# Twenty of 128 sums of turned states by ScalarE's scaled copy and GpSimd's addition, in chunks that are written out

## What was changed

In steps s of 6 and more (BY_POOL), the sum of the last block of positions, b = 3, is no longer one instruction of DVE. ACT copies the turned bank into one of two SBUF buffers (part_sum), scaled by C (at unit n + 7), and POOL adds the copy to yT (at unit n + 11). That is 10 of 64 sums per group, 20 of 128 per chunk. PE waits for ACT's copy before it fills that bank again. Room for the buffers comes from x1, which now lies in xwi; the load of a chunk's own rows therefore moves from unit 12 to 52. th has two buffers; ACT's chains of three or four instructions are cut into pieces at successive units; the product for dt, B and C uses bank_d in place of a bank_a; several entries of the lists of units move; and the loops over chunks are written out.

```diff
+BY_POOL = 6
+COPIES = 2
+COPY_LAG = 7
+SUM_LAG = 11
+
+
+def by_pool(n):
+    return n % TB == TB - 1 and n // TB % NS >= BY_POOL
+
+
+POOL_PER = sum(by_pool(n) for n in range(UNITS))
+DVE_PER = UNITS - POOL_PER
+assert POOL_PER % COPIES == 0
+
+
+def order_of(n):
+
+    return sum(by_pool(m) == by_pool(n) for m in range(n + 1))
+
+
...
-Z_HIGH_AT = [94, 108, 112, 114]
-SKIP_AT = [[78, 86, 110, 117], [14, 21, 32, 42]]
-DBC_AT = [87, 88, 89, 90, 91, 91, 92, 93]
-C_AT = 98
-DT_LOW_AT = [100, 102, 104, 106]
...
+Z_HIGH_AT = [86, 94, 96, 98]
+SKIP_AT = [[78, 85, 110, 117], [14, 21, 32, 42]]
+DBC_AT = [90, 90, 91, 91, 92, 92, 93, 94]
+C_AT = 101
+DT_LOW_AT = [102, 105, 108, 111]
...
-X1_AT = [60, 61, 62, 115, 116, 117]
+X1_AT = [60, 61, 62, 122, 123, 124]
...
-OWN_AT = 12
+OWN_AT = 52
...
-        x1 = sb("x1", TB, C)
...
-        th = sb("th", T)
+        th = sb("th", 2, T)
+        part_sum = sb("part_sum", COPIES, T)
...
-        xj, xws, xnT = xin, x1, xwi
+        x1 = xwi
+        xj, xws, xnT = xin, xo[:, 1], xwi
...
                             sp.wait_ge(a_full, a_use(k, "xln", FT - 1))
+                            sp.wait_ge(xo_ready, (k + 2) * TB)
                             load_own(k + 2)
...
+            sp.wait_ge(xo_ready, TB)
             load_own(1)
...
-            with sp.Fori(1, NCH - 2) as k:
+            for k in range(1, NCH - 2):
                 chunk(k)
...
-                nc.gpsimd.tensor_tensor(dst, dst, th[:], ALU.mult).then_inc(silu_done, 1)
+                nc.gpsimd.tensor_tensor(dst, dst, th[:, use % 2, :], ALU.mult).then_inc(silu_done, 1)
 
...
+
+            def add_copy(k, n):
+
+                g, s, b, i = n // (NS * TB), n // TB % NS, n % TB, k * POOL_PER + order_of(n)
+                if s == BY_POOL:
+                    pool.wait_ge(t_free, k * DVE_PER + order_of(n - TB))
+                pool.wait_ge(copied, i)
+                pool.wait_ge(summed, i - 1 + COPIES)
+                nc.gpsimd.tensor_tensor(yT[:, g, b, :], yT[:, g, b, :], part_sum[:, order_of(n) % COPIES, :],
+                                        ALU.add).then_inc(summed, 1)
...
+                            n = x - SUM_LAG
+                            if n >= 0 and by_pool(n):
+                                add_copy(k, n)
+                            elif n < 0 and not first and by_pool(n + UNITS):
+                                add_copy(k - 1, n + UNITS)
...
-            with pool.Fori(1, NCH - 1) as k:
+            for k in range(1, NCH - 1):
                 chunk(k)
             chunk(NCH - 1, last=True)
+            for n in range(UNITS - SUM_LAG, UNITS):
+                if by_pool(n):
+                    add_copy(NCH - 1, n)
 
         @block.scalar
...
+            def halves(dst, bias, use):
 
                 src = take()
-                if not first:
-                    act.wait_ge(silu_done, use - 1)
-                nc.scalar.activation(th[:], src[:], ACT.Tanh, bias=bias, scale=0.5).then_inc(act_self, 1)
-                v = me.next()
+                if use > 2:
+                    act.wait_ge(silu_done, use - 2)
+                held["use"] = use
+                nc.scalar.activation(th[:, use % 2, :], src[:], ACT.Tanh, bias=bias, scale=0.5).then_inc(act_self, 1)
+                held["tanh"] = me.next()
                 nc.scalar.activation(dst, src[:], ACT.Identity, bias=bias, scale=0.5).then_inc(a_free, 1)
-                act.wait_ge(act_self, v)
-                nc.scalar.activation(th[:], th[:], ACT.Copy, bias=1.0).then_inc(tanh_ready, 1)
-
-            def conv_out(i, use, first=False):
-                halves(u[:, i, :], convb[:, i:i + 1], use, first)
-
-            def dbc_out(k):
-                src = take()
+
+            def one_more():
+                act.wait_ge(act_self, held["tanh"])
+                nc.scalar.activation(th[:, held["use"] % 2, :], th[:, held["use"] % 2, :], ACT.Copy, bias=1.0).then_inc(tanh_ready, 1)
+
+            def conv_out(i, use):
+                halves(u[:, i, :], convb[:, i:i + 1], use)
+
+            def dbc_out(k, use):
+                act.wait_ge(d_full, use + 1)
                 act.wait_ge(b_stored, (k + 1) * 16)
-                nc.scalar.activation(dbc[0:E, :], src[0:E, :], ACT.Copy).then_inc(a_free, 1)
-                wait_taken()
+                nc.scalar.activation(dbc[0:E, :], bank_d[0][0:E, :], ACT.Copy).then_inc(d_free, 1)
+                act.wait_ge(d_free, use + D_BANKS)
                 act.dma_start(b_dram[bass.ds(k, 1)].rearrange("o s t -> (o s) t"), dbc[R:R + NS, :]).then_inc(b_stored, 16)
...
             def softplus_terms(i):
-
                 src = take()
                 nc.scalar.activation(du[:, i, :], src[:], ACT.Abs, bias=bdt[:, i:i + 1]).then_inc(act_self, 1)
-                v = me.next()
+                held["abs"] = me.next()
                 nc.scalar.activation(delta[:, i, :], src[:], ACT.Relu, bias=bdt[:, i:i + 1]).then_inc(a_free, 1)
-                act.wait_ge(act_self, v)
+
+            def softplus_log(i):
+                act.wait_ge(act_self, held["abs"])
                 nc.scalar.activation(du[:, i, :], du[:, i, :], ACT.Exp, scale=-1.0).then_inc(act_self, 1)
                 act.wait_ge(act_self, me.next())
...
+                s, b, i = n // TB % NS, n % TB, k * POOL_PER + order_of(n)
+                act.wait_ge(t_full, k * UNITS + n + 1 + TB)
+                act.wait_ge(summed, i)
+                nc.scalar.activation(part_sum[:, order_of(n) % COPIES, :], bank_t[b % T_BANKS][:], ACT.Copy,
+                                     scale=ccol[:, bass.ds((k % 2) * TB + b, 1), s]).then_inc(copied, 1)
+
             def save_state(k, g, s):
 
...
                 y = x - ACT_LAG
+                n = x - COPY_LAG
+                if n >= 0 and by_pool(n):
+                    copy_of(k, n)
+                elif n < 0 and not first and by_pool(n + UNITS):
+                    copy_of(k - 1, n + UNITS)
                 if y in DT_HIGH_AT:
                     if y == DT_HIGH_AT[0]:
-                        log_tables()
                         act.wait_ge(drive_ready, k * UNITS + DRIVE_FREE)
                     softplus_terms(G + DT_HIGH_AT.index(y))
-                    if y == DT_HIGH_AT[-1]:
-                        tanh_tables()
+                if y - 1 in DT_HIGH_AT:
+                    softplus_log(G + DT_HIGH_AT.index(y - 1))
+                if y - 2 == DT_HIGH_AT[-1]:
+                    tanh_tables()
+                if y - 2 in Z_LOW_AT + Z_HIGH_AT or y - 1 in CONV_AT and not last:
+                    one_more()
                 if y - 1 in Z_LOW_AT:
                     if y - 1 == Z_LOW_AT[0] and not first:
...
                         act.wait_ge(drive_ready, k * UNITS + NS * G + DRIVE_FREE)
                     softplus_terms(DT_LOW_AT.index(y))
-                    if y == DT_LOW_AT[-1]:
-                        tanh_tables()
+                if y - 1 in DT_LOW_AT:
+                    softplus_log(DT_LOW_AT.index(y - 1))
 
             def chunk(k, first=False, last=False, pre=True):
...
             chunk(0, first=True)
-            with act.Fori(1, NCH - 2) as k:
-                a.enter(k - 1)
-                me.enter(k - 1)
+            for k in range(1, NCH - 2):
                 chunk(k)
...
-                    mm.then_inc(a_full, 1)
+                    mm.then_inc(d_full, 1)
 
...
                 nc.tensor.matmul(dst[:], wdt[:, i * P:(i + 1) * P], dbc[:], start=True, stop=True).then_inc(a_full, 1)
+
+            def wait_left(k, n):
+
+                k, n = (k, n) if n >= 0 else (k - 1, n + UNITS)
+                if by_pool(n):
+                    pe.wait_ge(copied, k * POOL_PER + order_of(n))
+                else:
+                    pe.wait_ge(t_free, k * DVE_PER + order_of(n))
 
             def turn_h(k, g, s, b, first):
                 n = (g * NS + s) * TB + b
                 if b == 0:
                     pe.wait_ge(scanned, k * UNITS + (g * NS + s + 1) * G + SCAN_FREE)
                 if n >= T_BANKS or not first:
-                    pe.wait_ge(t_free, k * UNITS + n - T_BANKS + 1)
+                    wait_left(k, n - T_BANKS)
                 for q in range(G):
                     mm = nc.tensor.transpose(bank_t[b % T_BANKS][:, q * P:(q + 1) * P], hbuf[:, s % 2, q, b * P:(b + 1) * P], ident[:])
                 mm.then_inc(t_full, 1)
 
             def turn_y(k, g, b):
-                pe.wait_ge(t_free, k * UNITS + ((g + 1) * NS - 1) * TB + b + 1)
+                n = ((g + 1) * NS - 1) * TB + b
+                if by_pool(n):
+                    pe.wait_ge(summed, k * POOL_PER + order_of(n) + COPIES)
+                else:
+                    pe.wait_ge(t_free, k * DVE_PER + order_of(n))
                 dst = fill_d()
...
                 g, s, b = n // (NS * TB), n // TB % NS, n % TB
+                if by_pool(n):
+                    return
                 dve.wait_ge(t_full, k * UNITS + n + 1 + TB)
                 if s == 0:
```

(96 more changed lines are left out.)

## What the kernel has to compute

```python
# x (4096, 256), adj (4096, 4096)
a = adj + eye
d = sum(a, axis=1) ** -0.5
x = x + relu((d[:, None] * a * d[None, :]) @ layernorm(x) @ W.T + b)
h = layernorm(x) @ W_fc1.T + b_fc1
u, z = split(h @ W_in.T)                      # 1024 channels each
u = silu(causal_conv_of_4_taps(u) + conv_b)
dt, B_ssm, C_ssm = split(u @ W_xproj.T)       # 32, 16, 16
delta = softplus(dt @ W_dt.T + b_dt)
def step(h, ins):                             # over the 4096 rows; h is (channels, 16 states)
    h = exp(delta_t[..., None] * A) * h + (delta_t * u_t)[..., None] * B_t[:, None, :]
    return h, einsum('bds,bs->bd', h, C_t)
y = scan(step) + u * D
x = x + (y * silu(z)) @ W_out.T @ W_fc2.T + b_fc2
```

## The kernel as it stood

| | before |
|---|---|
| median of 3 runs | 2420.31 us (2419.22 to 2421.89) |
| the profiled execution's own time | 2419.3 us |
| its span in the profile | 2417.5 us |
| busy, share of the span: DVE | 2213.0 us, 92% |
| PE | 1942.8 us, 80% |
| POOL | 1676.1 us, 69% |
| ACT | 1300.4 us, 54% |
| mean granted clock of PE | 0.895 |

### Profiler output for the unedited kernel

How to read it: one execution, slowest core, us unless ns; L and a number is a source line. 1 busy time by engine, 2 the same in 40 slices (tenths; PEclk the granted TensorE clock), 3 DMA queues, 4 the chain that set the end, 5 groups by cost and what they waited for, 6 DMA issues and landing times.

```text
span 2417.5 us, 39735 instructions
## 1 busy us (share of the span) xinstructions
PE 1942.8 (80%) x9224; PEld 1296.0 (54%) x9224; DVE 2213.0 (92%) x2548; ACT 1300.4 (54%) x2300; POOL 1676.1 (69%) x1395
## 2 busy tenths in 40 slices
PE   6998968897889879896989698977988676766666
PEld 5776625554556446554555365645655443434444
DVE  5687449999999999999999999999999999999996
ACT  0111257556665656564755666565656575656432
POOL 1111158878787878787877788787878797788763
PEclk9999979998999989997999799988999798877567
DMA  8999425762486146723575257615772144111110
GB/s 315 392 416 414 165 62 162 193 173 71 127 219 191 49 140 178 209 89 102 160 203 149 63 146 204 188 46 148 196 206 60 38 111 118 54 35 44 35 35 9
DMA packets 229805, 357.52 MB, mean 148 GB/s; under 512 B 27024, under 2 KB 147472, under 8 KB 224944
## 3 DMA queue, kind: packets, MB, share of 16 engines
q1 hardware_dynamic: 215584, 335.62, 46.1%
q10 hardware_dynamic: 13968, 19.16, 2.3%
HBM read 331.33 MB, written 23.34 MB: 147 GB/s over the span
## 4 chain that ended last, share of the span: by engine, by line
POOL 36%; issue 34%; DVE 6%; PE 2%; POOLq 1%; ACT 1%; DVEq 0%; ACTq 0%
POOL big L506 29%; DVE yT L1269 3%; POOL big L496 3%; POOL big L489 3%; DVE big L1259 2%; PE bank_t L1019 1%; POOLq L505 1%; PE bank_d L1036 1%; POOL xo L483 1%; POOL big L491 0%; PE bank_a L989 0%; ACT decay L707 0%; DVE big L1278 0%; POOL rstd L476 0%; PE bank_a L953 0%
## 5 line engine op out<-in xcount | busy, mean ns | idle before, releaser
L506 POOL TENSOR_TENSOR big<-big,bcast 128x512 f32<-128x512 f32 x1024 | 1299.5, 1278 | 416.6 <-DVE big L1259 413.2
L1259 DVE TENSOR_TENSOR_SCAN big<-decay,state,big 128x512 f32<-128x512 f32 x1024 | 1303.2, 1273 | 69.9 <-ACT decay L707 30.4
L707 ACT ACTIVATE decay<-big,amat 128x512 f32<-128x512 f32 x1024 | 704.0, 690 | 805.8 <-DVE big L1259 794.1
L1019 PE MATMUL bank_t<-ident,big 128*128 128x128 f32 x4096 | 744.6, 311 | 410.5 <-DVE yT L1269 378.0
L1019 PEld LDWEIGHTS bank_t<-ident,big 128*128 128x128 f32 x4096 | 513.0, 156 | 879.1 <-DVE yT L1269 689.1
L1269 DVE SCALAR_TENSOR_TENSOR yT<-bank_t,ccol,yT 128x512 f32<-128x512 f32 x1024 | 741.5, 724 | 4.9 <-PE bank_t L1019 4.5
L926 PE MATMUL bank_g<-big,adj_r 128*128 128x256 f32 x1536 | 390.1, 388 | 0.0
L926 PEld LDWEIGHTS bank_g<-big,adj_r 128*128 128x128 f32 x1536 | 280.5, 195 | 53.5 <-issue 26.8
L953 PE MATMUL bank_a<-xlnT,win_c 128*128 (+1 forms) x512 | 294.4, 664 | 3.1 <-ACT big L640 2.1
L496 POOL TENSOR_TENSOR big<-big,th 128x512 f32<-128x512 f32 x128 | 163.3, 1276 | 33.6 <-ACT th L642 25.5
L468 POOL TENSOR_TENSOR ud<-ud,mhalf 128x1 f32<-128x1 f32 x32 | 17.6, 551 | 223.1 <-DVE ud L1196 223.1
(11 more groups left out here) (111 smaller groups left out, 1607.2 us busy)
## 6 DMA issues: line engine op xcount, KB each, us to landing
big<-in_adj SPq DMA_DIRECT2D x32, 2048.0 KB, 8.9
bcast<-b_scratch SPq DMA_DIRECT2D x256, 256.0 KB, 3.6
taps<-pre_scratch SPq DMA_DIRECT2D x224, 256.0 KB, 5.0
adj_r<-in_adjT SPq DMA_DIRECT2D x384, 128.0 KB, 3.0
big<-xw_scratch SPq DMA_DIRECT2D x384, 128.0 KB, 3.6
pre_scratch<-upre ACTq DMA_DIRECT2D x56, 256.0 KB, 6.0
adj_r<-in_adjT SPq DMA_DIRECT2D x32, 256.0 KB, 8.3
taps<-in_adjT SPq DMA_DIRECT2D x32, 256.0 KB, 8.9
```

Of the source, the lines that this page charges most:

```text
L506: nc.gpsimd.tensor_tensor(drive[:, unit % DRV_SLOTS, :], du[:, g * G + q, :], bcast[:, s % B_SLOTS, :], ALU.mult).then_inc(drive_ready, 1)
L707: nc.scalar.activation(decay[unit % DEC_SLOTS][:], delta[:, g * G + q, :], ACT.Exp, scale=amat[:, g * G + q, s:s + 1]).then_inc(decay_read ...
L1019: mm = nc.tensor.transpose(bank_t[b % T_BANKS][:, q * P:(q + 1) * P], hbuf[:, s % 2, q, b * P:(b + 1) * P], ident[:])
L1259: nc.vector.tensor_tensor_scan(hbuf[:, s % 2, q, :], decay[unit % DEC_SLOTS][:], drive[:, unit % DRV_SLOTS, :], state[:, s, g * G + q:g * ...
```

## Measured

Run time went down by 1.8%.

The changed kernel takes 2377.55 us (median of 4 runs, 2374.81 to 2379.96) against 2419.76 us, a ratio of 0.9824 with a 95% interval of 0.9807 to 0.9841: 42.2 us less. The forecast was 2362 us in a range of 2325 to 2410.

What follows compares the result with a forecast made beforehand. DVE was taken to bound the interior, with POOL limiting the gain. From 2420 us, 104 for moved sums came off, 52 for losses went back on, 6 for loop boundaries came off: about 2362 us, range 2325 to 2410.

Steps and rivals of the forecast that it cites:

- DVE bounds the interior: Interior stretches: DVE busy 243 of 250 us; taking 160 sums of 0.65 us off its path saves 104 us.
- POOL is the limit on the gain: Interior: POOL, 596 us busy in 750, gets 58 additions, 74 us; at full relief 670 of 712 us busy, 94%.
- units 35 to 75: Steps 6 to 15: POOL has about 60 operations, 76 us, against DVE's some 71; four drive slots absorb only part.
- half of the 104 us would be kept: All 160 moved sums: half of the 104 us saving taken as lost to POOL's load and PE's delayed refill.
- both its causes: POOL's limited room for additions and PE's refill waiting on ACT's copy, together taking half of the 104 us.
- the copy by ACT delays PE's refill: At 160 places PE refills a bank only after ACT's queued copy: a few tenths of a microsecond each, 30 us or so.
- the loop's boundaries cost a few microseconds: Loop boundaries over chunks disappear: a few microseconds gained, 6 us in the sum.
- The way to a slower end: Late copies at most places cost DVE over 0.7 us more than saved, POOL delays drives: about 2436 us; slower, chance 0.10.

## Looking back

### Why the time came out as it did, and the prediction with it

The change took 103 us of work off VectorE, the engine that sets the pace, and the time fell by only 42.2 us. The main cause is that GpSimd, which took the sums over, has no time to spare in the places where they fall: the transfer earned 17.4 us, and the other 25 come from edits beside it. Writing out the loop over chunks 1 to 5 gave 15.0 us (the kernel before with that alone: 2404.96 us). The other rearrangements gave 10.0 (everything but the transfer: 2394.95). The transfer of 160 sums gave only the remaining 17.4, since GpSimd became a limit in seven of eight chunks: with its additions cut to 32 of 512 columns the kernel took 2324.66 us, 52.9 less, and by the traces all of that lies in chunks 0 to 6. (The parts add up to 42.4, as the kernel before was measured again beside them, at 2419.96 us.)

- That DVE bounds the interior and every sum moved off it is on the path held, where nothing else was late. A moved sum brought the starts of two scans from 1.83 to 1.19 us apart, 0.64 us against the forecast's 0.65, and the last chunk, in which POOL has no work for a next one, became 11.8 us shorter for 20 sums.
- That POOL is the limit on the gain held in mechanism. It was 223.6 of 250 us busy, 89% (94% had been forecast, at full relief), but almost without a gap from unit 108 to 125 of a chunk, 36.69 of 37 us, as the busy times of that stretch in the kernel after show:

```profile
core 0: us, PE busy (x) PEld busy (x) DVE busy (x) ACT busy (x) POOL busy (x), PEclk, DMA share, GB/s
1063.00:1100.00 37.00, 23.59 (x124) 17.01 (x123) 31.73 (x40) 26.38 (x46) 36.69 (x30) 0.87 0.13 43
```

  The scan waited 73.8 us for drives, against 24.2 with all sums on DVE. The forecast had named units 35 to 75, where silu products are dense. POOL is full there too: in chunk 2 its 62 operations, 40 drives, 10 sums, 8 silu products and 4 xo additions as forecast, were busy for 75.1 of 78.3 us. But this place cost the scan only 12.0 us of waits for drives; 37.7 fell from unit 112 on, where four pairs of delta and du products lie. With the sums moved in the first group of channels alone the kernel took 2372.7 us: the other half of the transfer earned nothing.
- That half of the 104 us would be kept is the term that was mis-sized. 17.4 us were kept, a sixth. The waits for drives took 49.6 us, as much as the forecast had allowed for both its causes together, and 19.6 us more went into two groups of DVE instructions on SBUF operands that last longer while POOL is busy, which the forecast did not have (with POOL's additions cut to 32 columns both are back at their old times). The rest is 8.8 us of waits for the turned bank and some 8 us that the traces do not account for in full.
- That the copy by ACT delays PE's refill, some 30 us, was too large by the parts that could be measured: DVE's waits for the turned bank rose by 8.8 us over the kernel without the transfer, 8.4 of them at one place, unit 100 of chunks 0 to 6, and cutting the copies to 32 columns as well moved the time by 4 us, within the noise. PE itself waited 119 times for a copy, 150.9 us in all, but this seldom reached DVE. A copy took 669 ns, not 625.
- That the loop's boundaries cost a few microseconds, 6 in the sum, was too small: 15.0.
- The other rearrangements were taken as worth nothing, without a reason given, and gave 10.0. They also brought a loss of their own: the later load of the own rows holds up DVE's sum at unit 58 by 15.9 us in all, without the transfer. With the transfer, moving that load to unit 45 gave nothing (2375.94 us), as POOL was late at that place too.

So the time, 2377.55 against 2362 us, is closer than its terms. The transfer was overrated by 35 us (52 forecast, 17.4 measured), and the edits that the sum held for small were underrated by 19 (6 forecast, 25 measured); the two errors cancel for the most part, and that is luck.

The way to a slower end, a copy that comes late at most places, did not occur: the scan and the sum waited for the turned bank 38 times in all, 42.0 us. (The forecast's words there, over 0.7 us more than a copy saves, do not fit its own 160 times 0.1 us; only a cost of some 0.75 us against the 0.65 saved gives its 2436 us.) The Trainium skill, "Perfetto Trace Analysis", section Optimizing Scalar/DVE Operations, warns that VectorE and GpSimd share an SBUF read port, so that moving work between them might not help. This case's trace agrees with the warning, by 19.6 us on two groups of instructions, but that is the smaller part: the scan, which ran beside POOL all the time, kept 1275 ns (1273 before), and most of the loss is plain queueing at POOL.

### What to carry to other kernels

A helper's free share over a whole stretch (here 21%) does not tell what it can take on: lay its instructions beside the limiting engine's in windows of a few microseconds, as few as its buffers cover (here four drive slots), and give it work only where there is a gap. An addition of 1.28 us on the slow engine to save 0.64 us on the fast one pays only in real idle time; ten such sums did as well here as twenty. And when a diff carries rearrangements beside its headline, price them one by one, or build the kernel with the headline undone: here they were 25 of 42 us. Look at what stands behind a removed wait as well: here an earlier load bought nothing while GpSimd was late at the same place.

### What the runs showed of the hardware

A VectorE instruction with two SBUF inputs can be held off by a whole run of GpSimd instructions, not just by one. The addition of xwi and xin (128x512) takes 691 ns at its shortest. In the chunks of the kernel before it takes 1.33 to 1.58 us, beside one or two POOL instructions. At unit 61 it takes 1.41 to 3.36 us in the kernel after, 3.36 beside POOL instructions back to back, and 5.20 us with the load of the chunk's own rows issued at unit 45 in place of 52. It is not always held off for the whole run: at unit 123, in the midst of POOL's work, it took 1.63 us, and POOL's drive after it took 1.71 us in place of 1.28. The Trainium skill, "SBUF — State Buffer", section on the two separate sides, describes an exclusive lock on a shared port pair, which goes to whichever starts first and for its whole instruction: a GpSimd operation, or a VectorE operation with two SBUF inputs or in a 2-port mode. The trace agrees that this addition, with two SBUF inputs, suffers, and that the scan, which reads its decay from PSUM, does not (1275 ns against 1273 before); the 5.20 us span several GpSimd instructions.

The loop over chunks of 128 units, on five engines, cost 3.1 us per chunk against the same code written out (15.5 over five), 12.3 of the 15.5 in the last eight units of chunks 1 to 4 and the first eight of chunks 2 to 5, around the jump back. The instruction queues carried 253 packets in the looped kernel and 150 in the same kernel written out.

```profile
q8 instruction: 83, 1.36, 0.2%
q14 instruction: 170, 1.39, 0.2%
```

```profile
q8 instruction: 68, 1.11, 0.2%
q14 instruction: 82, 0.67, 0.1%
```

(Kernel before, then written out; queue, kind: packets, MB, share.) Written-out code fetched less, and in chunks 1 to 5 no stretch of eight units was over 0.2 us slower. Whether the loop's cost is this fetching or the jump itself was not separated.
